# Spreading B over the partitions: one fp32 one-hot product per state in place of a bf16 product over three parts

**Trace summary.** One profiled execution on the slowest core, in us unless ns is written; L12 is line 12 of the kernel. 1 busy time (PEld: TensorE's weight loads), 2 busy tenths in 40 slices (PEclk: granted clock), 3 DMA queues, 4 the chain that ended last, 5 costly groups with the idle time before them and its releaser, 6 DMA issues.

```text
span 1299.7 us, 15398 instructions
## 1 busy us (share of the span) xinstructions
PE 1170.3 (90%) x4646; PEld 677.2 (52%) x4646; DVE 842.5 (65%) x1281; ACT 666.7 (51%) x1112; POOL 712.9 (55%) x353
## 2 busy tenths in 40 slices
PE   9888899899899899899989986788899999999995
PEld 3233244434334345335334343344498988888895
DVE  5477899899989989989999989992101111111110
ACT  3636647656755846846756754342144344344341
POOL 6644646657757667767666757764223333333333
PEclk9688889899979989979979978978999999999998
DMA  2101311221221141141132141119677787677770
GB/s 65 47 16 49 82 48 34 73 76 59 72 81 51 46 103 65 49 104 58 55 84 78 40 107 58 58 51 190 165 175 170 174 191 172 173 176 175 177 173 2
DMA packets 99953, 124.15 MB, mean 96 GB/s; under 512 B 11122, under 2 KB 88386, under 8 KB 99904
## 3 DMA queue, kind: packets, MB, share of 16 engines
q1 hardware_dynamic: 81760, 99.00, 27.1%
q0 software_dynamic: 18144, 24.59, 9.9%
HBM read 93.67 MB, written 22.77 MB: 90 GB/s over the span
## 4 chain that ended last, share of the span: by engine, by line
PE 43%; issue 31%; POOL 16%; DVE 3%; DMA 3%; ACT 2%; POOLq 0%; DVEq 0%; ACTq 0%
PE hp L1591 13%; PE yp L1607 12%; POOL hc L473 11%; PE y_ps L929 3%; PE b_bc L800 3%; POOL lists L456 3%; DMA du<-sp_one 3%; PE tr L1573 2%; PE work L837 2%; PE work L845 2%; PE work L836 2%; DVE hst L1228 2%; DVE dbu L1243 1%; POOL post_rstd L203 1%; PE work L883 1%
## 5 line engine op out<-in xcount | busy, mean ns | idle before, releaser
L473 POOL TENSOR_TENSOR hc<-hst,c_bc 128x1536 f32<-128x1536 f32 x128 | 442.7, 3459 | 269.0 <-DVE hst L1228 264.7
L929 PE MATMUL y_ps<-hc,ident 128*128 128x512 f32 x768 | 392.2, 651 | 6.0 <-POOL hc L473 6.0
L1510 POOL DMA_INDIRECT out<-ys,token x80 | 123.4, 1542 | 247.4 <-DVE ys L1658 203.5
L929 PEld LDWEIGHTS y_ps<-hc,ident 128*128 128x128 f32 x768 | 153.1, 207 | 198.9 <-issue 188.3
L1658 DVE TENSOR_SCALAR ys<-yp,gate_c 128x192 f32<-128x192 f32 x80 | 29.7, 413 | 314.6 <-PE yp L1607 314.6
L1243 DVE TENSOR_TENSOR dbu<-du,b_bc 128x1536 f32<-128x1536 f32 x128 | 221.3, 1729 | 10.0 <-PE b_bc L915 5.6
L682 ACT ACTIVATE decay_ps<-delta,a_neg 128x512 f32<-128x512 f32 x256 | 169.6, 683 | 98.3 <-DVE hst L1228 97.8
L1591 PE MATMUL hp<-xp,w_sb 64*128 64x256 f32 x1440 | 166.2, 382 | 4.4 <-ACT xp L1533 4.4
L1547 ACT ACTIVATE hid<-hp 128x512 f32<-128x512 f32 x120 | 67.3, 595 | 191.0 <-PE hp L1591 191.0
L1228 DVE TENSOR_TENSOR_SCAN hst<-decay_ps,dbu 128x512 f32<-128x512 f32 x128 | 148.3, 1199 | 24.6 <-ACT decay_ps L682 24.4
L1607 PE MATMUL yp<-w_sb,hid 128*128 128x192 f32 x960 | 162.6, 326 | 0.0
(11 more groups left out here) (171 smaller groups left out, 1159.6 us busy)
## 6 DMA issues: line engine op xcount, KB each, us to landing
c_bc<-c_scratch SPq DMA_DIRECT2D x64, 512.0 KB, 3.7
w_sb<-w SPq DMA_DIRECT2D x40, 576.0 KB, 5.4
w_sb<-w SPq DMA_DIRECT2D x40, 288.0 KB, 4.0
xt<-lists SPq DMA_DIRECT2D x40, 197.0 KB, 4.6
w_sb<-w SPq DMA_DIRECT2D x40, 192.0 KB, 3.9
du<-sp_one POOLq DMA_DIRECT2D x7, 768.0 KB, 8.3
delta<-du POOLq DMA_DIRECT2D x7, 768.0 KB, 5.8
lists<-pad SPq DMA_DIRECT2D x8, 591.0 KB, 10.9
```

Of the source, the lines that this page charges most:

```text
L473: nc.gpsimd.tensor_tensor(hc[:, n % HS, :, :], hst[:, n % 2, :, :], c_bc[:, (n // CG) % 2, n % CG:n % CG + 1, :].broadcast_to([P, MT, CH]) ...
L929: mm = nc.tensor.matmul(y_ps[:, m, :], ident[:, :], hc[:, n % HS, m, :], start=False, stop=(n == N - 1))
L1510: nc.gpsimd.indirect_dma_start(out, bass.IndirectOffsetOnAxis(token[:, i, t:t + 1], 0), ys[:, i, t, :], None, bounds_check=TOK - 1, oob_is ...
```

**Timings so far.**

- time, median of 3 runs: 1299.79 us (1297.52 to 1301.88)
- profiled execution: its time, its span: 1301.51 us, 1299.7 us
- granted TensorE clock, mean over the span: 0.924
- TensorE (PE) busy: 1170.3 us, 90%
- VectorE (DVE) busy: 842.5 us, 65%
- GpSimd (POOL) busy: 712.9 us, 55%
- ScalarE (ACT) busy: 666.7 us, 51%
- from 152 to 830 us: PE, DVE busy; granted clock: 606.3, 637.5 of 678 us; 0.92

**Computes.**

```python
dbc = xin @ x_proj_w.T
dt, Bm, Cm = jnp.split(dbc, [DT_RANK, DT_RANK + N_STATE], axis=-1)
delta = jax.nn.softplus(dt @ dt_proj_w.T + dt_proj_b)
deltaA = jnp.exp(delta[..., None] * A)
deltaB_u = delta[..., None] * Bm[:, :, None, :] * u[..., None]
h = dA_t * h + dBu_t                      # step over the tokens
y = jnp.einsum('bdn,bn->bd', h, C_t)
```

**Change tried.** B's rows stay in fp32, as ScalarE takes them out of PSUM, in a tile with two slots (one for each chunk in turn). TensorE copies row n by one fp32 product of 16 rows: the stationary operand is column n of the identity, repeated 128 times by its access pattern. The tiles `sel`, `b_part` and `b_parts`, the load of `sel`, the casts and the subtractions go.

```diff
-            sel = sb("sel", [96, N, P], BF16, mctx)
...
-            bc_rows = sb("bc_rows", [32 + N, CH], F32, mctx)
-            b_rows, c_rows = bc_rows[0:N, :], bc_rows[32:32 + N, :]
-            b_part = sb("b_part", [N, CH], BF16, mctx)
-            b_parts = sb("b_parts", [96, 2, CH], BF16, mctx)
+            b_rows = sb("b_rows", [N, 2, CH], F32, mctx)
+            c_rows = sb("c_rows", [N, CH], F32, mctx)
...
-                for dst, src in ((vec[:, :], c128), (ident[:, :], ident_d), (sel[:, :, :], sel_d),
+                for dst, src in ((vec[:, :], c128), (ident[:, :], ident_d),
...
-                def take_first_part(c):
-                    pool.wait_ge(rows_ready, c + 1)
-                    nc.gpsimd.tensor_tensor(b_rows[:, :], b_rows[:, :], b_parts[0:N, c % 2, :], ALU.subtract)\
-                        .then_inc(part_taken, 1)
...
-                    nc.scalar.activation(b_parts[0:N, c % 2, :], work[k][B0:B0 + N, :], ACT.Copy)
-                    nc.scalar.activation(b_rows[:, :], work[k][B0:B0 + N, :], ACT.Copy).then_inc(rows_ready, 1)
+                    nc.scalar.activation(b_rows[:, c % 2, :], work[k][B0:B0 + N, :], ACT.Copy).then_inc(rows_ready, 1)
...
-                def middle_part(c):
-
-                    act.wait_ge(part_taken, c + 1)
-                    nc.scalar.activation(b_part[:, :], b_rows[:, :], ACT.Copy).then_inc(part_cast, 1)
-                    nc.scalar.activation(b_parts[32:32 + N, c % 2, :], b_rows[:, :], ACT.Copy).then_inc(part_cast, 1)
-
-                def last_part(c):
-                    act.wait_ge(middle_taken, c + 1)
-                    nc.scalar.activation(b_parts[64:64 + N, c % 2, :], b_rows[:, :], ACT.Copy).then_inc(parts_ready, 1)
...
-                        pe.wait_ge(parts_ready, c + 1)
+                        pe.wait_ge(rows_ready, c + 1)
 
                     pe.wait_ge(dbu_ready, c * N + n + 1)
-                    nc.tensor.matmul(b_bc[:, :], sel[:, n, :], b_parts[:, c % 2, :], start=True, stop=True)\
+                    nc.tensor.matmul(b_bc[:, :], ident[0:N, n:n + 1].broadcast_to([N, P]), b_rows[:, c % 2, :],
+                                     start=True, stop=True)\
                         .then_inc(b_bc_ready, 1)
...
-                nc.vector.memset(b_parts[:, :, :], 0.0)
...
-                def take_middle_part(c):
-
-                    dve.wait_ge(part_cast, 2 * c + 2)
-                    nc.vector.tensor_tensor(b_rows[:, :], b_rows[:, :], b_part[:, :], ALU.subtract)\
-                        .then_inc(middle_taken, 1)
```

More of the change, by code:

```diff
@@ L298, in mamba_moe @@
             rows_ready = sem("rows_ready")
-            part_cast = sem("part_cast")
-            part_taken = sem("part_taken")
-            parts_ready = sem("parts_ready")
             c_stored = sem("c_stored")
@@ L309, in mamba_moe @@
             correction_added = sem("correction_added")
-            middle_taken = sem("middle_taken")
             dt_ready = sem("dt_ready")
@@ L444, in _ @@
                         layer_norm_power(pool, pre_norm, 1)
-                    if g == GT - 6:
-                        take_first_part(0)
                     if g == 3 * TPC + 5:
@@ L481, in scan_chunk @@
                         if c + 1 < NCH:
-                            if n == 7:
-                                take_first_part(c + 1)
                             if n == 11:
@@ L503, in _ @@
             def _(act):
-                act.wait_ge(weights_in, 16 * 11)
+                act.wait_ge(weights_in, 16 * 10)
                 nc.scalar.preload_act_table_set(EXP_LN)
@@ L716, in scan_chunk @@
                                 relu_out(c + 1, 1)
-                                middle_part(c + 1)
                             if n == 10:
@@ L723, in scan_chunk @@
                                 softplus_minus(c + 1)
-                            if n == 12:
-                                last_part(c + 1)
                         if begun and n == 11:
@@ L777, in _ @@
                 first_one_of(1)
-                middle_part(0)
                 first_exp_of(2)
@@ L782, in _ @@
                 first_ln_of(1)
-                last_part(0)
                 first_ln_of(2)
@@ L803, in _ @@
                 spin(16, ones[:, :])
-                pe.wait_ge(weights_in, 16 * 11)
+                pe.wait_ge(weights_in, 16 * 10)
                 def claim(use):
@@ L1290, in scan_chunk @@
                         if more:
-                            if n == 10:
-                                take_middle_part(c + 1)
                             if n == 14:
@@ L1304, in _ @@
                 norm_moments(0)
-                dve.wait_ge(weights_in, 16 * 11)
+                dve.wait_ge(weights_in, 16 * 10)
                 for k, (whole, rest) in enumerate((gamma, beta)):
@@ L1340, in _ @@
                 first_gate_rows(1)
-                take_middle_part(0)
                 first_correction(2)
```

**Outcome.** New time over old: 1.0467, so slower.

The changed kernel takes 1359.85 us (median of 4 runs, 1359.60 to 1361.47), the kernel before 1299.43 us beside it: a ratio of 1.0467, 95% interval 1.0447 to 1.0486, so some 60 us slower. The range of the prediction ended at 1345 us.

The account below looks back on a forecast made before the run. VectorE and TensorE were taken as both nearly full in the scan. 1300 + 19 (2.7 us for each of seven chunks) + 3 for products at the slow clock - 4 for start-up gave 1318 us, range 1289 to 1345.

Parts of the forecast that it names:

- Where the change acts: Scan stage, eight chunks from 60 to 850 us: VectorE and TensorE both nearly full, and the change puts work on TensorE.
- What one product costs: Broadcast product in the scan: 0.83 us more TensorE time for each of 128, 106 us in all, 13.3 us per chunk.
- The clock: Scan: a fuller TensorE may idle less and keep 2.4 GHz; half of 6.7 us per chunk won, 3.3 us.
- the priced fall at 362 us: Clock granted at 0.52 from 362 to 376 us after TensorE idled, taking 6.7 us of its work from each chunk.
- less slow time can come with a fuller TensorE: Strongest way to the other side: full clock through every chunk, ending at 1288 us; chance of faster by over 0.3%: 0.19.
- What the idle time and the lead absorb: Per chunk, 4.2 us fit in idle TensorE at 421 to 451 us, some 3 us in the lead; about 6 reach VectorE.
- A lead of 3 us: From 362 to 421 us, broadcasts run ahead by no more than the scans between two uses, some 3 us.
- Start-up: Ahead of the first scan, ScalarE's idling for the first part and its casts go: some 4 us saved, once.
- products at the slow clock: A term of 3 us added to the forecast sum for products that run at the slow clock.

**Why the prediction was wrong.**

The main cause of the outcome: the kernel is slower by 60 us because the fp32 product of 16 rows holds TensorE longer than the bf16 product did, by 0.94 us on average, 128 times, 120 us, in a scan in which TensorE had only 94 us of idle time. 57 us of it went into idle time (94 down to 37 us), none was given back by the clock (79 us lost before, 80 after), and 64 us lengthened the scan. With the chain removed and the bf16 product kept, the kernel took 1294.4 us beside 1296.8, so the product carries the whole loss; with that product padded to 128 rows of zeros, so that it holds TensorE for 0.86 us, it took 1317.1 us. That the clock gave nothing back is a part of the loss and not a consequence of the held time alone: with fp32 products of 128 rows that held TensorE nearly as long (752 us of work against 750) the loss of clock was 39 us and the time 1328.6 us.

- **Where the change acts: right.** It was said that TensorE and VectorE are both nearly full in the scan, and that the added product, not the removed chain, decides. VectorE's waits for the broadcast grew from 5.6 to 35.5 us, for the router's logits from 7.4 to 26.5, for ScalarE's decays from 27.8 to 50.1.
- **What one product costs: too small, by 14 us.** 0.83 us more was charged, read from a 64-row product, less the bf16 one. The product itself measured that to the point (1.05 against 0.22 us), but it also makes the 128-row products behind and ahead of it 0.10 us longer each. The 64-row product from which the price was read had this on it too: the 128-row product ahead of it takes 0.96 us, not 0.86.
- **The clock: the step that failed.** Half of the slow time was counted as won, 3.3 us for each of seven chunks, 23 us, on the ground that a fuller TensorE idles less. It did idle less, and won nothing: clock lost 79 and 80 us. The rest of 2.60 us for ScalarE's `xn_b`, behind which the priced fall at 362 us stood, did go. But TensorE still rested for 1.8 to 1.9 us while VectorE read the broadcast for the last time, ahead of the router's products (1.86 us at 476.78), and from 258 us on each of the six such rests was followed by a fall of 10 to 14 us. In the kernel before, the same rest (1.85 us at 346.15) once passed with the router's products at full clock, 0.32 us each, and a fall of some 3 us behind them. That less slow time can come with a fuller TensorE was no empty premise: a zero product of 128 rows put elsewhere brought the loss of clock from 79 to 39 us. It was not a thing to count on, at half or at any share.
- **What the idle time and the lead absorb: a little too much.** 64 of 106 us were to be absorbed, 57 of 120 were. A lead of 3 us was set off in each chunk anew; that a TensorE that hardly rests does not build it up again would explain the difference, and was not measured. The chunk is also 100 us long (803 by 8), not 90: the two falls of the clock from which it was taken lie in different steps.
- **Start-up: right.** 4 us were forecast, 5 came: the first broadcast starts at 56 instead of 61 us.

In rough numbers: 18 us forecast, 23 for the clock, 14 for the size of the product and the 5 left, put down to the lead, make the 60 measured. The 3 us forecast for products at the slow clock were given without a working, and no run shows them apart.

Latency, the rival in which the longer product between two reads of `b_bc` is the cause, was refused as the main one. A zero product over 128 rows into another tile, which leaves the step from `dbu` to `b_bc` as short as it was, made the kernel slower by 1.7%; the bf16 product issued five times, which delays `b_bc` as the change does, made it slower by 3.1%, not 4.7%. TensorE's work and idle time differ by 4 us between the two, its lost clock by 20 (59 against 39); whether the later `b_bc` brought that about stays open.

What stays open: why some falls of the clock are long and some short at the same place. They do not go by the number of rows. With five bf16 products in place of one and no 16-row product, a rest of 1.7 us ahead of the router was followed by 14 us at the lower clock at 365, 577 and 789 us, and a rest of 1.9 us by a fall of 3 us, behind the router, at 473 and 684. With 128-row fp32 products held nearly as long as 16-row ones, the fall was short at 461 us and 14 us long at 672. A 16-row product put elsewhere (a zero product into `y_ps`) took as long as the change, 1359.6 us, at more work (774 us) and with 51 us of clock lost. So of the 41 us of clock that lie between the changed kernel and the one with 128-row products held nearly as long, no run shows that the 16 rows are the cause; nor was it tested whether it is the spacing of the rests, 109 to 110 us each time in the changed kernel and 104 to 109 in the other.

**What to carry to other kernels.**

Before an engine that is 90% busy is given more work, set the added held time, read from start to start and with what it does to its neighbours on both sides, against that engine's idle time in the same stretch. Not all of the idle time can be used: of 94 us the fillings tried here used 35 to 62. A product over few rows in a stream of 128-row products is worth a try padded to 128 rows with zeros: here that took 43 us off for one memset and a larger tile. Don't count on the clock as a refund: it came back with some fillings of about the same length and not with others, and only a run tells.

**What the runs showed of the hardware.**

A 16-row fp32 product of 512 columns holds TensorE for 1.05 us and the 128-row products ahead of it and behind it for 0.10 us longer each; over 128 rows it is 0.86 us and nothing. A 16-row product's weights, and those of the product behind it, start loading only as the product itself starts, where with 128 rows throughout each load starts 0.43 us behind the last, under a running product. A bf16 product of 96 rows just ahead of a 16-row product takes 0.30 us in place of 0.22. A stationary operand that repeats one column by its access pattern loads in 0.19 us over 128 rows, like a full one. And the granted clock is not told by the busy share: 829.79 of 867 us busy went with 0.91, 790.57 of 837 with 0.95, and from 478 to 492 us it stood at 0.51 with TensorE busy for 14.00 of 14 us.
